# A decoder block on one core: attention tiles of eight heads on quarters of the array

### Which function is being tuned?

```python
def _L0_attn_ref(x, Wqkv, Wout):          # 8 heads of 64, RoPE, window
    qkv = (x @ Wqkv).reshape(B, T, 3, H, HD).transpose(2, 0, 3, 1, 4)
    q, k, v = rope(qkv[0]), rope(qkv[1]), qkv[2]
    attn = jnp.einsum('bhqd,bhkd->bhqk', q, k) * scale
    mask = (j <= i) & (j > i - 64)
    attn = jax.nn.softmax(jnp.where(mask, attn, -jnp.inf), axis=-1)
    return jnp.einsum('bhqk,bhkd->bhqd', attn, v).transpose(...).reshape(B, T, H * HD) @ Wout
# _L0_xattn_ref(q, k, v, w_q, w_k, w_v, w_o): the same with 16 heads, keys and values from ctx,
#                                             a causal mask and no RoPE
# _L0_ffn_ref: gelu(x @ ternary(W_fc).T), layer norm with weight and bias, @ ternary(W_proj).T
x = x + _L0_attn_ref(_layernorm(x), Wqkv, Wout)
x = x + _L0_xattn_ref(_layernorm(x), ctx, ctx, w_q, w_k, w_v, w_o)
x = x + _L0_ffn_ref(_layernorm(x), W_fc, ln_w, ln_b, W_proj)
```

### Which lines change?

A tile becomes eight heads of one sequence, 48 tiles in place of 96. Queries are taken in halves of 64: the upper half against all 128 keys, the lower half against the first 64 keys alone, so that 3 of 4 blocks of the score matrix are computed. Every score product works on a quarter of the array (64 rows by 64 columns), so that four heads (`r`, `c`) have a quarter each; the zeroed halves of the key tile go. The products with V use half columns, and quarters for the lower queries. Scores of a tile take two banks and there is one such pair (before: two single banks); transposes and the product with V share another pair (before: one bank and two). The transposes of the layer norms get a bank of their own. The rotated rows are placed by DMA, in 32 pieces a step, and a DMA moves part of V to other partitions. The layer norms ahead of attention are scaled by ScalarE instead of VectorE. The loops on the engines are written out, and the order of work on every engine is new. The core of the diff:

```diff
-        ps_s = [ps("ps_s0"), ps("ps_s1")]
-        ps_t = ps("ps_t")
+        def ps(name, banks=1):
+            return ctx.enter_context(nc.psum_tensor(name, [P, 512] if banks == 1 else [P, banks, 512], F32))
+        ps_s = ps("ps_s", 2)
+        ps_to = ps("ps_to", 2)
         ps_p = [ps("ps_p0"), ps("ps_p1")]
-        ps_o = [ps("ps_o0"), ps("ps_o1")]
         ps_x = ps("ps_x")
-
+        ps_y = ps("ps_y")
...
+            def place(n, c):
+                sp.wait_ge(rotated, 4 * n + c + 1)
+                wait_if(sp, s_ready, 2 * (n - 1))
+                dst = q_t if c % 2 else k_t
+                for j in range(TH):
+                    pair, r = 4 * (n % 2) + 2 * (c // 2) + j // 2, j % 2
+                    for ab in range(2):
+                        row = HD * r + 32 * ab
+                        sp.dma_start(dst[row:row + 32, pair, :], ropec[32 * j:32 * j + 32, c, ab, :]
+                                     ).then_inc(placed[c], 16)
+            def v_first(h, b):
+                sp.wait_ge(v_ready, 2 * h + b + 1)
+                sp.dma_start(v_low[H:P, b, :], v_t[0:H, b, h % 2, 256:512]).then_inc(v_moved[b], 16)
...
+            def scores(h, b):
+                t = 2 * h + b
+                if h < 8:
+                    for c in range(4):
+                        pe.wait_ge(placed[c], 128 * (h + 1))
+                else:
+                    pe.wait_ge(q_ready, 2 * (h - 8) + 2)
+                    pe.wait_ge(k_ready, 2 * (h - 8) + 2)
+                wait_if(pe, subbed, t)
+                mask = mask_w if h < 8 else mask_c
+                for r in range(2):
+                    for c in range(2):
+                        rows = slice(HD * r, HD * r + HD)
+                        mm(ps_s[H * c:H * c + H, r, 0:SW], ident_b[rows, rows], mask[rows, :], start=True, stop=False)
                 for s in range(2):
...
+                    for half in (1, 0):
+                        for r in range(2):
+                            for c in range(2):
+                                rows, pair = slice(HD * r, HD * r + HD), 4 * (h % 2) + 2 * s + c
+                                keys = k_t[rows, pair, b * T:(b + 1) * T]
+                                rhs, at, n = (keys, T * s, T) if half else (keys[:, 0:H], S1 + H * s, H)
+                                last = mm(ps_s[H * c:H * c + H, r, at:at + n],
+                                          q_t[rows, pair, b * T + H * half:b * T + H * half + H], rhs,
+                                          start=False, stop=s == 1 and not half)
+                last.then_inc(s_ready, 1)
...
+            def tr(h, b):
+                t = 2 * h + b
+                pe.wait_ge(normed, 2 * t + 2)
+                wait_if(pe, ol_ready, t)
+                p = prob[:, t % NP, :, :]
+                for r in range(2):
+                    for at in (0, T, S1):
+                        last = nc.tensor.transpose(ps_to[:, r, at:at + T], p[:, r, at:at + T], ident)
+                last.then_inc(transposed, 1)
+            def av(h, b):
+                t = 2 * h + b
+                pe.wait_ge(pt_ready, t + 1)
+                pe.wait_ge(v_ready, t + 1)
+                pe.wait_ge(v_moved[b], 16 * (h + 1))
+                pT = probT[:, t % 2, :, :]
+                for r in range(2):
+                    for s in range(2):
+                        for c in range(2):
+                            col = (2 * (2 * s + c) + r) * HD
+                            mm(ps_to[HD * c:HD * c + HD, s, r * T + H:r * T + T], v_t[:, b, h % 2, col:col + HD],
+                               pT[:, r, s * T + c * H:s * T + c * H + H], start=True, stop=True)
+                for r in range(2):
+                    for s in range(2):
+                        for c in range(2):
+                            col, rows = (2 * c + r) * HD, slice(HD * s, HD * s + HD)
+                            keys = v_low[rows, b, col:col + HD] if s else v_t[rows, b, h % 2, col:col + HD]
+                            last = mm(ps_to[HD * c:HD * c + HD, s, r * T:r * T + H], keys,
+                                      pT[rows, r, S1 + c * H:S1 + c * H + H], start=True, stop=True)
+                last.then_inc(av_done, 1)
...
+            def a_step(n):
+                h = n + 1
+                last = n == G - 1
+                v0, v1 = (v_ready, 2 * n + 1), (v_ready, 2 * n + 2)
+                if last:
+                    pe.wait_ge(w2_ready, 6)
+                    b_q(0, 0, v0)
+                    b_q(0, 1, v1)
                 else:
...
+                    a_qk(h, 0, v0)
+                    a_qk(h, 1, v1)
+                scores(n, 1)
+                if last:
+                    b_k(0, 0, (q_ready, 1))
                 else:
...
+                    a_qk(h, 2, (roped, 4 * h + 1))
+                if n == 1:
+                    pe.wait_ge(wo_ready, 1)
+                if n:
+                    a_out(n - 1, 0)
+                tr(n, 0)
+                if last:
+                    b_k(0, 1, (q_ready, 2))
+                else:
+                    a_qk(h, 3, (roped, 4 * h + 2))
+                av(n, 0)
+                if n:
+                    a_out(n - 1, 1)
+                tr(n, 1)
+                ln_x(n + 2, (X.xl_ready, n + 2))
+                if last:
+                    b_v(0, 0, (k_ready, 1))
+                else:
+                    a_v(h, 0, (roped, 4 * h + 3))
+                av(n, 1)
+                if last:
+                    b_v(0, 1, (k_ready, 2))
+                else:
+                    a_v(h, 1, (roped, 4 * h + 4))
+                scores(n + 1, 0)
+            for n in range(G):
+                a_step(n)
...
+            def b_odd(n):
+                h, hb = 8 + 2 * n + 1, 2 * n + 2
+                fc, more = n >= 2, n < G - 1
+                if fc:
+                    c_out(n - 2, 0)
+                scores(h, 1)
+                if n == 1:
+                    bias_row()
+                if fc:
+                    c_out(n - 2, 1)
+                if more:
+                    b_q(hb, 0, (hl_ready, 4 * (n - 2) + 3) if fc else (v_ready, 2 * h + 1))
+                tr(h, 0)
+                if more:
+                    b_q(hb, 1, (hl_ready, 4 * (n - 2) + 4) if fc else (v_ready, 2 * h + 2))
+                if n + 2 < G:
+                    if n == 0:
+                        pe.wait_ge(thr_step, 1)
+                    elif n == 1:
+                        pe.wait_ge(cb_ready, 1)
+                    ln_x(8 + n + 2, (C.xl_ready, n - 1) if n >= 2 else (X.xl_ready, 8 + n + 2))
+                av(h, 0)
+                if more:
+                    b_k(hb, 0, (q_ready, 2 * hb + 1))
+                tr(h, 1)
+                if n:
+                    ln_c(n - 1, (X.xl_ready, min(8 + n + 3, 16)))
+                if more:
+                    b_k(hb, 1, (q_ready, 2 * hb + 2))
+                av(h, 1)
+                if more:
+                    b_v(hb, 0, (k_ready, 2 * hb + 1))
+                    b_v(hb, 1, (k_ready, 2 * hb + 2))
+                if n:
+                    if n == 1:
+                        pe.wait_ge(tern_ready, 2)
+                    c_fc(n - 1, 0, (v_ready, 2 * (h + 1) + 1) if more else (hl_ready, 4 * (n - 2) + 3))
+                    c_fc(n - 1, 1, (g_ready, 4 * (n - 1) + 1))
+                if more:
+                    scores(h + 1, 0)
...
+            def max_sub(h, b):
+                t = 2 * h + b
+                dve.wait_ge(s_ready, t + 1)
+                m = [mx[:, t % 2, 4 * k:4 * k + 4].rearrange("p (r s) -> p r s", r=2) for k in range(2)]
+                s = q_part(ps_s[:, :, 0:SW])
+                for k in range(2):
+                    nc.vector.reduce_max(m[k], s[k], AX_X).then_inc(maxed, 1)
+                wait_if(dve, transposed, t - NP + 1)
+                for k, part in enumerate(q_part(prob[:, t % NP, :, :])):
+                    dve.wait_ge(maxed, 2 * t + k + 1)
+                    last = tt(part, s[k], bcast(m[k], T if k == 0 else H), ALU.subtract)
+                last.then_inc(subbed, 1)
+            def row_sum(h, b):
+                t = 2 * h + b
+                dve.wait_ge(exped, t + 1)
+                for k, part in enumerate(q_part(prob[:, t % NP, :, :])):
+                    last = nc.vector.reduce_sum(
+                        sm[:, t % 2, 4 * k:4 * k + 4].rearrange("p (r s) -> p r s", r=2), part, AX_X)
+                last.then_inc(summed, 1)
+                dve.wait_ge(summed, t + 1)
...
+            def a_step(n):
+                h = n + 1
+                last = n == G - 1
+                max_sub(n, 0)
+                if not last:
+                    a_rope(h, 0)
+                row_sum(n, 0)
+                if not last:
+                    a_rope(h, 1)
+                max_sub(n, 1)
+                if not last:
+                    a_rope(h, 2)
+                row_sum(n, 1)
+                o_lo(n, 0)
+                if not last:
+                    a_rope(h, 3)
```

(297 more changed lines are left out.)

1194 lines of the change are left out of this document (380 added, 814 removed).

### What did one profiled run look like?

How to read it: one execution, slowest core, us unless ns; L and a number is a source line. 1 busy time by engine, 2 the same in 40 slices (tenths; PEclk the granted TensorE clock), 3 DMA queues, 4 the chain that set the end, 5 groups by cost and what they waited for, 6 DMA issues and landing times.

```text
span 641.5 us, 12420 instructions
## 1 busy us (share of the span) xinstructions
PE 588.1 (92%) x4274; PEld 505.1 (79%) x4274; DVE 459.6 (72%) x973; ACT 372.1 (58%) x723; POOL 255.4 (40%) x248
## 2 busy tenths in 40 slices
PE   2699899899889989979999999999999999999975
PEld 2588788788777868858988978988988898897765
DVE  5887797788776586885596498388479559549755
ACT  3767977887885385265356455456535535645531
POOL 2674475457445250144055044124315405404430
PEclk9999999999999999999999999999999999999999
DMA  8100001000000310000000000000001000000001
GB/s 294 54 35 34 0 34 33 0 33 33 23 23 6 123 43 1 2 16 2 1 18 1 1 18 2 1 0 16 0 0 65 16 0 0 17 2 0 18 1 34
DMA packets 10849, 15.97 MB, mean 25 GB/s; under 512 B 704, under 2 KB 8640, under 8 KB 10816
## 3 DMA queue, kind: packets, MB, share of 16 engines
q1 hardware_dynamic: 10816, 15.54, 7.2%
HBM read 13.44 MB, written 2.10 MB: 24 GB/s over the span
## 4 chain that ended last, share of the span: by engine, by line
PE 66%; DVE 13%; ACT 12%; issue 7%; POOL 1%; DMA 0%; ACTq 0%; DVEq 0%; POOLq 0%
PE ps_p L332 10%; PE ps_p L334 9%; PE ps_p L333 9%; PE ps_s L367 7%; ACT k_t L694 7%; PE ps_o L387 6%; PE ps_t L376 5%; ACT q_t L694 3%; DVE mx L994 3%; PE ps_p L474 3%; PE ps_x L332 3%; PE ps_x L333 3%; PE ps_x L334 2%; PE ps_p L475 2%; DVE sm L1005 2%
## 5 line engine op out<-in xcount | busy, mean ns | idle before, releaser
L1292 POOL TENSOR_TENSOR prob<-prob,rc 128x512 f32<-128x512 f32 x96 | 99.6, 1042 | 286.4 <-DVE rc L1008 286.3
L703 ACT ACTIVATE prob<-prob 128x512 f32<-128x512 f32 x96 | 59.7, 630 | 109.7 <-DVE prob L1000 109.4
L367 PE MATMUL ps_s<-k_t,q_t 128*128 128x256 f32 x384 | 99.4, 382 | 0.0
L994 DVE TENSOR_REDUCE mx<-ps_s 128x4 f32<-128x512 f32 x96 | 65.5, 683 | 29.3 <-PE ps_s L367 29.3
L367 PEld LDWEIGHTS ps_s<-k_t,q_t 128*128 128x128 f32 x384 | 73.9, 192 | 10.0
L1005 DVE TENSOR_REDUCE sm<-prob 128x4 f32<-128x512 f32 x96 | 64.8, 675 | 19.3 <-ACT prob L703 19.3
L1000 DVE TENSOR_TENSOR prob<-ps_s,mx 128x512 f32<-128x512 f32 x96 | 66.4, 692 | 6.4
L694 ACT ACTIVATE probT<-ps_t 128x512 f32<-128x512 f32 x96 | 57.1, 594 | 19.2 <-PE ps_t L376 18.6
L1013 DVE TENSOR_TENSOR ol<-ps_o,oh 128x256 fp32r<-128x256 f32 x96 | 39.5, 413 | 37.0 <-ACT oh L694 36.5
L376 PE MATMUL ps_t<-const,prob 128*128 128x128 f32 x384 | 60.7, 281 | 0.7 <-POOL prob L1292 0.6
L694 ACT ACTIVATE k_t<-ropec 32x256 f32<-32x256 f32 x128 | 53.0, 414 | 6.3 <-POOL ropec L1299 4.8
(11 more groups left out here) (140 smaller groups left out, 1676.4 us busy)
## 6 DMA issues: line engine op xcount, KB each, us to landing
stage<-wx SPq DMA_DIRECT2D x8, 512.0 KB, 3.3
craw<-ctxT SPq DMA_DIRECT2D x8, 256.0 KB, 2.5
out<-x_sb SPq DMA_DIRECT2D x8, 256.0 KB, 2.2
x_sb<-x SPq DMA_DIRECT2D x1, 1792.0 KB, 12.9
w1raw<-wqkv SPq DMA_DIRECT2D x3, 512.0 KB, 6.4
fraw<-wfcT SPq DMA_DIRECT2D x1, 1024.0 KB, 4.9
fraw<-wprojT SPq DMA_DIRECT2D x1, 1024.0 KB, 7.5
woraw<-wout SPq DMA_DIRECT2D x1, 512.0 KB, 8.1
```

The source lines that it names most:

```text
L367: last = mm(ps_s[t % 2][:, s * 2 * P:(s + 1) * 2 * P], q_t[:, pair, b * T:(b + 1) * T], k_t[:, pair, b, :, :], start=False, stop=s == 1)
L703: nc.scalar.activation(prob[:, t % 4, :], prob[:, t % 4, :], ACT.Exp, scale=SCALE).then_inc(ph.exped, 1)
L994: nc.vector.reduce_max(mx[:, t % 4, :], s, AX_X).then_inc(ph.maxed, 1)
L1292: tt(p, p, bcast(rc[:, t % 4, :], P), ALU.mult).then_inc(ph.normed, 1)
```

### What were the times without the change?

| | before |
|---|---|
| measured, median of 3 | 646.47 us |
| span of the profiled execution | 641.5 us |
| TensorE busy | 588.1 us (92%), 4274 matmuls |
| VectorE, ScalarE, GpSimd busy | 459.6, 372.1, 255.4 us |
| maximum, difference, sum of one tile (VectorE) | 683, 692, 675 ns, 96 times each |
| exponential, normalisation of one tile (ScalarE, GpSimd) | 630, 1042 ns, 96 times each |
| copies that place the rotated keys (ScalarE) | 53.0 us in 128 copies of 414 ns |
| first and last score product | 24.5 and 592.9 us; those of cross-attention begin at 217.6 us |

### Faster or slower?

The kernel now needs 10.3% more time.

The changed kernel takes 712.06 us (median of 4 runs, 709.61 to 713.69) against 645.65 us before: a ratio of 1.103 with a 95% interval of 1.099 to 1.107. It is 66 us slower.

A forecast was written before the change was run, and what follows sets the result against it. TensorE was taken to bound the kernel: 646 us, less 24 for attention tiles, less 20 for placing copies taken off ScalarE, plus 10 of bank waits, gives 612 us, range 572 to 645.

The forecast's parts named there:

- taking the placing copies off ScalarE: Self-attention: rotated keys and queries no longer placed by ScalarE copies, saving 2 to 3 us a step, 20 us in all.
- 40 to 45 ns for a quarter instruction: TensorE's score tiles: estimated time per quarter-array instruction, 36 of them making 1.5 us a tile.
- a tile of 3.9 us: Attention on TensorE: scores 1.5, V products 1.7, transposes 0.7 us for eight heads, in place of 4.4 us.
- 24 us saved in all: Attention on TensorE: 3.9 in place of 4.4 us a tile, summed over 48 tiles.
- The slow case that the prediction named: TensorE attention: quarters don't overlap, 74 ns per short instruction, tile 5.7 us, time near 698 us; chance of slower 0.17.
- give back some 10 us in all: TensorE waits for evictions of single bank pairs: 1 us in each of about 10 to 15 half-steps.

### Why was the prediction wrong?

**The main cause: 32 small DMAs a step through one queue.** The prediction said that taking the placing copies off ScalarE would save 2 to 3 us a step of self-attention, and put no price on the DMAs that take their place. That step failed. The pieces also grew in number: the kernel before made 24 copies a step on ScalarE, 16 of 32 rows for the keys and 8 of 64 rows for the queries (53.0 and 26.6 us in all, of which the table of the profile before has the keys alone), and the change makes 32 DMAs. SyncE's queue takes 0.63 us for each piece, 20.1 us for the 32 of a step, and the last piece of a step gates its scores. The step rose from 22.8 to 30.2 us, and the first score product moved from 24.5 to 39.0 us; together these two stages are 53.7 of the 67.8 us by which the span grew. With the same bytes in 8 pieces a step in place of 32 (rows of heads mixed, so that the attention values are other ones) the kernel took 629.45 us, not 712.06, so the number of pieces costs 82.6 us; with 16 pieces it took 636.6 us. The bytes of a piece hardly matter to the queue: a piece of 32, 64 or 128 rows costs the queue 0.62, 0.60 and 0.56 us.

The Trainium skill says in "DMA: Bandwidth & Descriptors", section "Issuing engines are not separate DMA queues", that issuing from several engines saves only the sequencer's time to initiate a DMA, which it calls usually small relative to the DMA itself. Here the measurement differs: 0.63 us of issue is a third of the 1.9 us that a piece takes to land, and 32 in a row are the path.

**What removed copies are worth depends on where they stand.** With the placing back on ScalarE, as 32 copies of 0.42 us, the kernel took 713.07 us, no better than by DMA: in that order the copies all stood behind the second exponential, and ScalarE waited 7.7 us a step ahead of them. With eight of them moved into the second of these waits the kernel took 695.9 us. With half of the rotated rows placed by DMA and half by ScalarE, side by side, it took 670.89 us, with the same tiles and every value in its place; so the tiles are not what costs those 41 us. What binds is a row of pieces in series between the rotation and the next scores, on whichever engine. How fast an order made for ScalarE would be with these tiles was not tried, nor were pieces issued from the queues of two engines.

**The clock made the stall dearer.** In one step of self-attention of the changed kernel (stretch, its length, then busy us and instructions of TensorE's products, its weight loads, VectorE, ScalarE and GpSimd, the granted clock, DMA share and GB/s):

```profile
120.00:125.00 5.00, 0.00 (x0) 0.00 (x0) 0.00 (x0) 0.49 (x1) 0.00 (x0) 0.80 0.21 51
125.00:128.40 3.40, 0.00 (x0) 0.00 (x0) 0.00 (x0) 0.00 (x0) 0.00 (x0) 0.50 0.24 59
128.40:130.00 1.60, 1.55 (x36) 1.53 (x36) 0.00 (x0) 0.00 (x0) 0.00 (x0) 0.50 0.55 98
```

TensorE did nothing from 120 us on, the clock fell from 1.00 (2.4 GHz) to 0.50 (1.2 GHz), and the first tile of scores took 1.74 us where 0.96 is usual. That lies inside the loop of rotation, placing and scores. It is a consequence of the stall: with 8 pieces a step the clock is 1.00 in the stretch from 100 to 140 us.

**The short instructions were dearer in the forecast than on the chip.** The prediction took 40 to 45 ns for a quarter instruction, a tile of 3.9 us and 24 us saved in all. Measured are 27 ns in a score tile and 32 ns with V, and attention takes TensorE 66 us less over all 48 tiles (200 to 135 us, from start to start and without idle time; 128 us in the run with 8 pieces, where the clock stays up). The slow case that the prediction named, quarters that do not overlap, is refuted: the time came out near its 698 us, by another way. The Trainium skill says in "TensorEngine Tiling (Array Packing)", section "Tiling Modes", that different tiles of the array can load weights and multiply in parallel; the 27 ns agree with that.

**Where those 66 us went.** Over the whole span, TensorE's idle time between its first and last product rose by 106 us, from 40 to 146, 70 of them before cross-attention begins, and its other products took 31 us more, in part at the low clock. In self-attention the saving lay under the DMA queue; with 8 pieces a step those eight steps take 160.4 us, 32.7 less than before, and the kernel is 2.5% faster than before. The prediction expected to give back some 10 us in all, by waits behind the single pairs of banks. In cross-attention alone it was more than three times that, and mostly not those banks: from start to start the attention of a step fell from 16.4 to 10.3 us, but the step only from 52.1 to 51.1 us, which over seven steps gives back 36 us. Only 0.6 us of the waits in a step are for the pair of score banks. TensorE's waits in a step rose from 0.8 to 4.0 us, most of them around the transposes of the feed-forward part, which share two banks with the projections and now have nothing between them and the next user. Between the 5.1 us given back and the 3.2 us of added waits lie 1.9 us, and 1.2 of them are the clock again: behind those waits it was granted at 0.50, and six products of a projection took 2.72 us, 0.43 us from one to the next where 0.23 is usual. With transposes of constant rows in the feed-forward part, which waited for no layer norm, the clock was 1.00 through the step, the six products took 1.50 us, the step 49.1 us and the kernel 699.3 us: 2 us of a step are the wait for the norm and the clock behind it. The other 0.7 us were not isolated.

**The end.** Last step and tail grew by 19.1 us, which the prediction did not have, and they did so with 8 pieces too (88.6 us). Some is work moved: six projections, 10.6 us, now lie in the last step, where two with 3.0 us lay before, while the last step of self-attention fell from 33.0 to 21.2 us. Some is waiting: TensorE's waits there rose from 9 to 19 us. The largest are for the last layer norms, as the group of the feed-forward transposes shows for the whole kernel (busy, mean ns, then idle before them and who ended it):

```profile
L487 PE MATMUL ps_p<-const,g 128*128 128x128 f32 x128 | 20.3, 298 | 21.0 <-DVE g L1179 8.6 <-POOL g L1255 8.3 <-DVE hTl L1092 2.6
```

The 8.6 us on VectorE are all in the tail. No run took away either of the two by itself.

### What carries over to other kernels?

Price a DMA by its issue as well as its landing: when a step needs many small pieces, multiply their number by the queue's time for one (0.63 us here, for 32 or 64 rows alike) and compare that with the step. Work that leaves one engine for another in as many pieces, or more (here 24 copies became 32 DMAs), is still a row in series. Fewer and larger pieces shorten it (629 us, though here with rows in other places, so that a layout which allows them is still to be found), and so do two engines side by side (671 us, still slower than before). A sum of an engine's work (13.6 us of copies) says little until the order tells whether they lie in a wait or behind one. A saving on the bounding engine is only a bound on the gain: here attention took 66 us less of TensorE's time, and the kernel 66 us more. A wait can cost more than its length, as the clock behind it shows.

### What did the runs show of the hardware?

- SyncE's queue takes nearly the same time for a DMA of 32, 64 or 128 rows of 1 KB: 8 in 4.98 us, 4 in 2.38 us, 2 in 1.12 us.
- Products on quarters of the array overlap well: 4 bf16 masks of 384 columns and 32 float32 instructions of 64 and 128 columns take 0.96 us together, 27 ns each; with V on halves and quarters 32 in 1.01 us.
- In the idle stretch before the scores the granted clock went from 1.00 to 0.50, and a tile of scores right after it took 1.74 us, not 0.96.
- In cross-attention TensorE stood for 1.35 us, transposed for 1.09 us and stood for 1.04 us again. From 437.59 to 440.31 us after that its granted clock was 0.50, and products of 512 columns started 0.43 us apart in place of 0.23.
